# Three ScalarE products per row for q, k and the small tile of v, and row 0 of the convolution on VectorE alone

## The edit

In stage 1, rows 1 to 31 of k0, q0 and k_rest get a third product on ScalarE (tap 2) with an adding DMA of its own, so VectorE takes six taps; in stage 2 v_rest does so from row 2 on, and v0 keeps two. The third product is written over the second, so it waits until the second has been added. In row 0 of stage 1 VectorE takes all nine taps and ScalarE none. The accumulators become rings of three in stage 1 and four in stage 2; ScalarE, and no longer VectorE, waits until one is free. The products have a buffer for each tile (16 slots in place of 8 shared). The bias of k0 is made ahead of the other three. The squares signal after every four slots.

```diff
+PRODUCTS = {m: 2 if m == "v0" else 3 for m in DVE_TILES + STAGE2}
+def products(m, r):
+    if r < 2 and m in STAGE2:
+        return 2
+    return 0 if m in DVE_TILES and r == 0 else PRODUCTS[m]
...
+        product_mem = sb("product_mem", [P, 16, W])
...
+        def conv_of(m, r):
+            if m in STAGE1:
+                return conv[m][r % 3]
+            return conv[m][(r - 1) % 4] if r else conv[RING_OF[m]][(ROWS1 + r) % 3]
...
-            def add_second(m, r):
-                pool.wait_ge(first_made[m], r + 1)
-                pool.wait_ge(second_made[m], r + 1)
-                pool.dma_start(first(m, r), second(m, r), accum_op=ALU.add).then_inc(second_added[m], DMA)
+            def add_product(m, r, n):
+                pool.wait_ge(product_made[m], made(m, r, n))
+                pool.dma_start(conv_of(m, r), product_of[m], accum_op=ALU.add).then_inc(product_added[m], DMA)
...
-            biases(STAGE1, psum[:, 2, :]).then_inc(gn_pe, 1)
-            pe.wait_ge(bias_ready, 2)
+            biases(STAGE1[:1], psum[:, 2, :]).then_inc(gn_pe, 1)
...
+            def product(m, r, n):
+                g, i = first_set(m) + r, NAMES.index(m)
+                act.wait_ge(u_evac, u_count(g, m))
+                if n == 0:
+                    free_conv(m, r)
+                    to = conv_of(m, r)
+                else:
+                    tile, row, last = (m, r, n) if m in STAGE1 or added(m, r, n) > 1 else (RING_OF[m], ROWS1 - 1, PRODUCTS[RING_OF[m]])
+                    if added(tile, row, last) > 1:
+                        act.wait_ge(product_added[tile], DMA * (added(tile, row, last) - 1))
+                    to = product_of[m]
+                act.activation(to, u[m][:, g % 4, :, n:n + W], ACT.Identity, scale=taps[:, i, n:n + 1]).then_inc(product_made[m], 1)
             def begin_products(tiles, r):
                 for m in tiles:
-                    first_tap(m, r)
-                    if m == tiles[0]:
-                        second_tap(m, r)
+                    product(m, r, 0)
+                    product(m, r, 1)
             def end_products(tiles, r):
-                for m in tiles[1:]:
-                    second_tap(m, r)
+                for m in tiles:
+                    for n in range(2, products(m, r)):
+                        product(m, r, n)
...
                 take_u(groups[0])
                 take_pixels("k0", r, (0, 1))
                 if r + 2 < ROWS1:
-                    end_products(DVE_TILES, r + 2)
+                    end_products(DVE_TILES[:1], r + 2)
                 take_u(groups[1])
                 take_pixels("k0", r, (2, 3))
...
+                elif r + 2 < ROWS1:
+                    end_products(DVE_TILES[1:], r + 2)
                 take_u(groups[2])
...
             def tap(m, r, k):
-                if k == FIRST_ON_DVE:
-                    before = first(m, r)
-                    dve.wait_ge(second_added[m], DMA * (r + 1))
...
-                    elif r >= 2:
-                        used(dve, m, r - 2)
+                if k == products(m, r):
+                    if k:
+                        dve.wait_ge(product_added[m], DMA * added(m, r, k - 1))
```

More of the change, by code:

```diff
@@ L71, with tap_count, made, added @@
 RING_OF = {v: k for k, v in USED_BY.items()} | {m: m for m in STAGE1}
[L74 to L80, removed]
 DVE_TILES = ["k0", "q0", "k_rest"]
+PRODUCTS = {m: 2 if m == "v0" else 3 for m in DVE_TILES + STAGE2}
[3 more added lines that the diff above has]
+    return 0 if m in DVE_TILES and r == 0 else PRODUCTS[m]
+def tap_count(m, r, k):
+    return sum(len(TAPS) - products(m, n) for n in range(r)) + k - products(m, r) + 1
+def made(m, r, n):
+    return sum(products(m, i) for i in range(r)) + n + 1
+def added(m, r, n):
+    return sum(products(m, i) - 1 for i in range(r) if products(m, i)) + n
 U_RING = {"k0": 4, "q0": 4, "k_rest": 4, "q_rest": 2}
@@ L206, in conv_preact_core @@
         logits = logits_mem[0:LQ, 0:HEADS * LK].rearrange("p (h n) -> p h n", h=HEADS)
-        junk = [sb(f"junk{n}", [P, OWN, W]) for n in range(2)]
+        junk = sb("junk", [P, OWN, W])
         result = sb("result", [P, 2, OWN, OUT_COLS])
-        second_mem = sb("second_mem", [P, 8, W])
+        product_mem = sb("product_mem", [P, 16, W])
         u_start = {m: PAD * sum(U_RING[n] * SLOTS[n] for n in STAGE1[:i]) for i, m in enumerate(STAGE1)}
@@ L216, in two @@
             return [conv_mem[:, first:first + n], conv_mem[:, first + n:first + 2 * n]]
-        conv = {"k0": two(0, 8), "q0": two(16, 4), "k_rest": two(24, 4), "q_rest": [conv_mem[:, 32:36]] * 2,
-                "v0": two(0, 8) + [conv_mem[:, 24:32]], "v_rest": two(16, 4) + [junk[0][:, :, :]]}
         result_slots = result[:, :, :, :].rearrange("p q s w -> p (q s w)").rearrange("p (s w) -> p s w", w=W)
[L224 to L237, removed]
+        conv = {"k0": two(0, 8) + [result_slots[:, 0:8]], "q0": two(16, 4) + [result_slots[:, 8:12]],
+                "k_rest": two(24, 4) + [logits_mem[:, 0:4 * W].rearrange("p (s w) -> p s w", w=W)],
+                "q_rest": [conv_mem[:, 32:36]] * 3,
+                "v0": two(0, 8) + [conv_mem[:, 24:32], qk_mem[:, 2 * HEADS * W:].rearrange("p (s w) -> p s w", s=8)],
+                "v_rest": two(16, 4) + [conv_mem[:, 32:36], junk[:, :, :]]}
+        product_of = {"k0": product_mem[:, 0:8], "q0": product_mem[:, 8:12], "k_rest": product_mem[:, 12:16],
+                      "v0": product_mem[:, 0:8], "v_rest": product_mem[:, 8:12]}
+        def conv_of(m, r):
+            if m in STAGE1:
+                return conv[m][r % 3]
+            return conv[m][(r - 1) % 4] if r else conv[RING_OF[m]][(ROWS1 + r) % 3]
         k_t = qk_mem[:, 0:2 * C * CHUNKS].rearrange("p (x c s) -> p x c s", x=2, s=CHUNKS)
@@ L289, in conv_preact_core @@
         CONSTS, LATE_CONSTS, EXTRA_COPIES = 6, 3, 12
-        squares = [(m, r) for r in range(ROWS1) for m in STAGE1 if m != "q_rest" or r % 2 == 0]
+        squares = [(m, r, part) for r in range(ROWS1) for m in STAGE1 if m != "q_rest" or r % 2 == 0 for part in range(SLOTS[m] // 4)]
         squared_at = {square: n + 1 for n, square in enumerate(squares)}
@@ L387, in _, with add_products @@
         def _(pool):
-            def add_second(m, r):
-                pool.wait_ge(first_made[m], r + 1)
-                pool.wait_ge(second_made[m], r + 1)
-                pool.dma_start(first(m, r), second(m, r), accum_op=ALU.add).then_inc(second_added[m], DMA)
+            def add_product(m, r, n):
+                pool.wait_ge(product_made[m], made(m, r, n))
+                pool.dma_start(conv_of(m, r), product_of[m], accum_op=ALU.add).then_inc(product_added[m], DMA)
+            def add_products(tiles, r):
+                for n in range(1, max(PRODUCTS[m] for m in tiles)):
+                    for m in tiles:
+                        if n < products(m, r):
+                            add_product(m, r, n)
             def add_out(r):
@@ L399, in add_out @@
                 pool.dma_start(out[:, r], result[:, r % 2], accum_op=ALU.add).then_inc(out_stored[r % 2], DMA)
-            for r in range(ROWS1):
-                for m in DVE_TILES:
-                    add_second(m, r)
+            for r in range(1, ROWS1):
+                add_products(DVE_TILES, r)
             for r in range(2):
-                for m in STAGE2:
-                    add_second(m, r)
+                add_products(STAGE2, r)
             for r in range(ROWS2 + 1):
                 if r + 2 < ROWS2:
-                    for m in STAGE2:
-                        add_second(m, r + 2)
+                    add_products(STAGE2, r + 2)
                 if r == 1:
@@ L429, in _, with biases @@
             pe.wait_ge(weights_scaled, 2)
-            def biases(tiles, bank):
-                for i, m in enumerate(tiles):
+            def biases(tiles, bank, at=0):
+                for i, m in enumerate(tiles, at):
                     n, col, halves = TILES[m]
@@ L509, in to_pixels @@
                             s, half = a, j
-                        mm = pe.transpose(small_bank(f)[:, P * a:P * (a + 1)], conv[m][r % 2][:, s, P * half:P * (half + 1)], ident[:, :])
+                        mm = pe.transpose(small_bank(f)[:, P * a:P * (a + 1)], conv_of(m, r)[:, s, P * half:P * (half + 1)], ident[:, :])
                     mm.then_inc(small_ready, 1)
@@ L654, in take_u @@
                     if g == SETS1 and j == 0:
-                        act.wait_ge(bias_ready, 3)
+                        act.wait_ge(bias_ready, 5)
+                    if g == 0 and m == STAGE1[1] and j == 0:
+                        act.wait_ge(bias_ready, 4)
                     f, t = u_index[g, m, j], g - first_set(m)
@@ L662, in take_u @@
                         else:
[L663 to L666, removed]
+                            tile, row, rows = (RING_OF[m], before, ROWS1) if before < SETS1 else (m, before - SETS1, ROWS2)
+                            if row >= rows:
```

(91 more changed lines are left out.)

66 lines of the change are left out of this document (25 added, 41 removed).

## What the kernel has to compute

```python
x = x + conv(group_norm(x))          # x: (2, 192, 256, 256) f32, 32 groups

def conv(x):                         # 8 heads
    qkv = einsum('oc,bchw->bohw', qkv_w, x)                  # 1x1, 192 -> 576 channels
    qkv = depthwise_conv_3x3(qkv, dw_w, padding='SAME')
    q, k, v = split(qkv, 3, axis=1)                          # per head: (192, pixels of the head)
    q, k = l2norm(q), l2norm(k)
    attn = softmax(einsum('bhcn,bhdn->bhcd', q, k) * temperature)
    return einsum('oc,bchw->bohw', proj_w, einsum('bhcd,bhdn->bhcn', attn, v))
```

## Where the time went without the edit

| what | before |
|---|---|
| median of 3 runs | 1794.88 us |
| the profiled execution: time, span | 1798.37 us, 1796.6 us |
| VectorE (DVE) busy | 1572.0 us, 87% |
| TensorE (PE) busy | 1404.4 us, 78% |
| ScalarE (ACT) busy | 1064.7 us, 59% |
| q0 software_dynamic (the adding DMAs): MB, share of 16 engines | 104.87, 30.3% |
| one tap on DVE, 128x2048 / 128x1024 | 2342 / 1277 ns |
| one product on ACT, 128x2048 / 128x1024 | 1999 / 1153 ns |
| one adding DMA, 1024 KB / 512 KB, issue to landing | 7.5 / 4.6 us |
| chain that ended last | PE 39%, ACT 26%, DMA 14%, DVE 12%, issue 9% |

### Profiler output for the unedited kernel

One profiled execution on the slowest core, in us unless ns is written; L12 is line 12 of the kernel. 1 busy time (PEld: TensorE's weight loads), 2 busy tenths in 40 slices (PEclk: granted clock), 3 DMA queues, 4 the chain that ended last, 5 costly groups with the idle time before them and its releaser, 6 DMA issues.

```text
span 1796.6 us, 25211 instructions; the slowest of 8 cores (1771.5 to 1796.6 us)
## 1 busy us (share of the span) xinstructions
PE 1404.4 (78%) x10058; PEld 775.4 (43%) x10058; DVE 1572.0 (87%) x1143; ACT 1064.7 (59%) x2329; POOL 126.9 (7%) x150
## 2 busy tenths in 40 slices
PE   0002687988988888888988978978977699999986
PEld 0001123454454444444444445435424466556664
DVE  5777396999989999999999999999985899999791
ACT  0000646777777877877877777767575465555431
POOL 0000000000000000000000000000000011111000
PEclk9999998999999999999999999999989799999996
DMA  9997454454544544543633633733464388877662
GB/s 308 333 337 234 126 142 96 116 146 95 123 127 93 144 119 87 159 109 89 166 91 100 173 82 100 181 84 100 135 181 105 87 194 191 183 180 178 131 117 42
DMA packets 40164, 259.78 MB, mean 145 GB/s; under 512 B 7184, under 2 KB 7568, under 8 KB 24176
## 3 DMA queue, kind: packets, MB, share of 16 engines
q0 software_dynamic: 20736, 104.87, 30.3%
q1 hardware_dynamic: 19312, 153.31, 25.6%
HBM read 147.00 MB, written 25.18 MB: 96 GB/s over the span
## 4 chain that ended last, share of the span: by engine, by line
PE 39%; ACT 26%; DMA 14%; DVE 12%; issue 9%; POOLq 0%; POOL 0%; ACTq 0%; SPq 0%; DVEq 0%
PE psum L465 12%; PE psum L488 10%; ACT junk L723 8%; DVE conv_mem L995 8%; DMA result<-second_mem 7%; DMA u_mem<-x_img 7%; PE psum L470 7%; ACT u_mem L679 6%; ACT second_mem L754 5%; PE psum L518 5%; ACT qk_mem L702 3%; ACT result L736 2%; DVE qk_mem L914 2%; PE psum L600 1%; PE psum L585 1%
## 5 line engine op out<-in xcount | busy, mean ns | idle before, releaser
L995 DVE SCALAR_TENSOR_TENSOR conv_mem<-u_mem,taps,conv_mem 128x2048 f32<-128x2048 f32 (+1 forms) x747 | 1208.4, 1688 | 1.2 <-ACT u_mem L679 0.3
L465 PE MATMUL psum<-x_ring,w_main 128*128 128x512 f32 (+1 forms) x1104 | 426.8, 632 | 123.7 <-ACT u_mem L679 108.0
L679 ACT ACTIVATE u_mem<-psum,u_bias 128x512 f32<-128x512 f32 x382 | 241.8, 688 | 220.4 <-PE psum L470 220.4
L465 PEld LDWEIGHTS psum<-x_ring,w_main 128*128 128x128 f32 (+1 forms) x1104 | 132.8, 167 | 298.9 <-ACT u_mem L679 182.2
L470 PE MATMUL psum<-x_ring,w_rest 64*128 64x512 f32 (+1 forms) x1104 | 241.4, 648 | 0.0
L723 ACT ACTIVATE junk<-conv_mem 128x256 f32<-128x256 f32 x576 | 232.1, 425 | 0.2
L488 PE MATMUL psum<-u_mem,pair_diag 128*128 128x512 f32 x384 | 191.2, 652 | 35.3 <-ACT qk_mem L702 35.3
L518 PE MATMUL psum<-qk_mem 128*96 128x192 f32 x1024 | 190.1, 348 | 23.4 <-ACT qk_mem L702 23.4
L518 PEld LDWEIGHTS psum<-qk_mem 128*96 128x96 f32 x1024 | 176.1, 175 | 43.9 <-ACT qk_mem L702 27.2
L754 ACT ACTIVATE second_mem<-u_mem,taps 128x1024 f32<-128x1024 f32 (+1 forms) x114 | 168.6, 1510 | 39.0 <-DMA result<-second_mem 39.0
L510 PEld LDWEIGHTS psum<-ident,conv_mem 128*128 128x128 f32 x1152 | 123.6, 141 | 126.5 <-issue 100.2
(11 more groups left out here) (88 smaller groups left out, 990.5 us busy)
## 6 DMA issues: line engine op xcount, KB each, us to landing
x_ring<-x_k SPq DMA_DIRECT2D x34, 1536.0 KB, 7.2
u_mem<-x_img SPq DMA_DIRECT2D x23, 2048.0 KB, 20.1
result<-second_mem POOLq DMA_DIRECT2D x34, 1024.0 KB, 7.5
x_ring<-x_v SPq DMA_DIRECT2D x18, 1536.0 KB, 8.3
result<-second_mem POOLq DMA_DIRECT2D x34, 512.0 KB, 4.6
logits_mem<-second_mem POOLq DMA_DIRECT2D x32, 512.0 KB, 6.3
qk_mem<-second_mem POOLq DMA_DIRECT2D x14, 1024.0 KB, 11.1
out_dram<-x_own SPq DMA_DIRECT2D x16, 768.0 KB, 7.9
```

Of the source, the lines that this page charges most:

```text
L465: pe.matmul(to, w_main[:, col:col + width], x_ring[:, x_set % 2, s:s + 3:2, :], start=True, stop=False)
L679: ins = act.activation(rows, bank, ACT.Identity, bias=u_bias[:, i:i + 1])
L995: dve.scalar_tensor_tensor(acc, u[m][:, (g + dy) % 4, :, dx:dx + W], taps[:, i, k:k + 1], before, ALU.mult, ALU.add).then_inc(taps_done[m], 1)
```

## On the chip

New time over old: 1.0824, so slower.

The changed kernel takes 1944.23 us (median of 10 runs) against 1794.55 us for the kernel before: the ratio is 1.0824 with a 95% interval of 1.0804 to 1.0844. It is 8% slower. The ratio is taken from the runs in which no die showed a markedly lower granted clock than the other, so it is a little off the quotient of the medians.

What follows compares the result with a forecast made beforehand. The prediction took the loop of TensorE and ScalarE over two banks to pace stage 1, and VectorE stage 2. Stage 1 plus 15 to 40 us, start minus 6, stage 2 minus 8: about plus 12, so 1807 us, range 1782 to 1842.

Steps and rivals of the forecast that it cites:

- VectorE does not set the pace: Stage 1: VectorE works 32.6 of a 34.2 us row, but TensorE and ScalarE wait for each other over the two banks.
- The work put on ScalarE, 4.3 us a row: Stage 1: 2.0 + 1.15 + 1.15 us a row more on ScalarE, most of it falling into its idle time.
- the 15 to 40 us: Stage 1: the net cost forecast over 31 rows, plus 15 to 40 us.
- The doubled traffic: The adding DMAs double, and the DMA share goes from 0.48 to about 0.8.
- the loss in the handing over: Stage 1, ScalarE and TensorE: an estimated 0.5 to 1 us a row lost, a second gap between evacuations being filled.
- a later add costs now and then: Stage 1: with more adding DMAs, an add that lands later costs occasionally; no separate size given.
- k0's add alone, 8.15 us: Stage 1: the chain goes through the product, 8.15 us of DMA and back to ScalarE, which waits every second row.
- the products moved ahead of it: Stage 1, ScalarE: products placed before the wait for k0's add were to fill that wait partly.
- one tap less on a full VectorE: Stage 2: saves up to 1.2 us of 23.9 us a row, until TensorE stops it after about eight rows: minus 8 us.
- the start 6 us: Start of the kernel: a gain of some 6 us, as products no longer stand between the first evacuations.

## Looking back

### Why the prediction was wrong

The prediction was 1807 us, about 0.7% slower, with 1782 to 1842 us as its range; the changed kernel took 1944.23 us, 8.2% slower.

**The main cause.** Each third product is written over the second, so ScalarE must stand until the DMA has added the second, and it works in program order: the evacuations behind the product stand with it, and TensorE behind them for its two banks. ScalarE's waits for such adds went from 39.0 to 197.8 us, and TensorE's waits for ScalarE's evacuations of the 1x1 convolution from 108.0 to 200.2 us. Shown for stage 2: with a spare buffer for v_rest's third product, so that only ScalarE's wait goes and the product, its add and its place stay, the kernel took 1890.72 us instead of 1944.23. Shown for stage 1: with q's and k's third products made at the same places but into a scratch tile, as many bytes added, and two products for v_rest, the stage took 1059.8 us (mean of the four cores whose granted clock was not lowered). With the waits in place and two products for v_rest it took 1153.0 us, with no third products at all 1045.7 us (means of eight cores). So in stage 1 the waits cost 93 us, and the third products' work and adds together 14 us.

**What held.** In stage 1 VectorE does not set the pace; TensorE and ScalarE do, handing each other two banks. VectorE lost 146 us of work and the kernel gained nothing by it: with six taps on VectorE, the third products' work on ScalarE and none of the waits, stage 1 took 1059.8 us, with seven taps and no third products 1045.7 us. The work put on ScalarE, 4.3 us a row, mostly fell into its idle time, as predicted: with that work alone, no third adds and no waits for them, and two products for v_rest, the kernel took 1802.66 us, 1.3% or some 24 us more than with two products everywhere, within the 15 to 40 us that the prediction had put down for stage 1. The doubled traffic did little either: the stage without waits ran at a DMA share of 0.84, and cores at the same granted clock took 1053.6 us with the doubled adds and 1052.9 to 1053.6 us without.

**The step that failed in stage 1.** The prediction put the loss in the handing over at 0.5 to 1 us a row, with "a later add costs now and then". It had taken k0's add alone, 8.15 us, and had laid the products moved ahead of it against that time. But each of the three tiles has such a wait: in a row of the changed kernel they were 1.53, 2.83 and 2.30 us. They came one behind the other, the last evacuation so late that TensorE stood 5.49 us. The row cost 36.5 us instead of 34.2. The right comparison was 33.2 us, the row with the rest of the change and two products, so the third products cost 3.3 us a row on the profiled cores, and 110 us of the kernel's time for q and k (1884.62 us with them, 1774.21 us without, both with two products for v_rest).

**The step that failed in stage 2.** The prediction saw one tap less on a full VectorE, minus 8 us. It priced no wait there at all. The second product of v_rest is made 1.27 us of other work ahead of the third, and its add takes 8.00 us from issue to landing, so ScalarE stood 7.22 us. With two products for v_rest the kernel took 1884.62 us instead of 1944.23: plus 60 us where minus 8 had been put down. This could be read ahead of time from the order in the diff and from the profile of the kernel before. A 512 KB add took 4.6 us there (median) for q0 in stage 1, but v_rest's own, from the third row of stage 2 on, took 12.6 us:

```profile
conv_mem<-junk POOLq DMA_DIRECT2D x14, 512.0 KB, 12.6
```

**The term that was left out.** A TensorE that stands for a bank pays again afterwards. After 5.49 us of idle time four matmuls took 3.78 us at a granted clock of 0.50, the 1.2 GHz level; four others of the same kind in that row took 1.99 us at 1.00, the 2.4 GHz level. TensorE's busy time grew by 46 us with no work added. How much of the loss is this and how much the bare waiting, no run tells apart.

**The gain that was not seen.** The prediction gave the start 6 us. In the changed kernel the first scores begin at 289.5 to 301.8 us on the eight cores, before at 290.8 to 299.1: no gain. The change without its third products is faster than the kernel before, 1774.21 us and a ratio of 0.9879. Its first scores begin at 281.3 to 284.0 us, on average 13 us earlier than before, and its stage 1 is 19 us shorter (1045.7 against 1064.6 us, means of eight cores). Separate buffers took away the 39.0 us of waits for adds that the kernel before had, since q0's second product no longer waits for k0's add. Which part of the change gave how much of this was not tried.

### What to carry to other kernels

Before an instruction is put on an in-order engine that evacuates for another, compare the time from issue to landing of the DMA that it must wait for with the work that stands in its order between that DMA's source and itself: here 8.00 us against 1.27 us. Take the landing time from the same place of the program, not from another tile's. If the DMA is longer, give the data a buffer of its own and let the queue that issues the DMAs do the waiting; here that took back 54 of 60 us with the work and the bytes unchanged. Idle time and busy time say that work fits in; they say nothing on whether it stands still in front of others.

### What was not expected of the hardware

A 512 KB add lands in 8.5 us (median) in the changed kernel, where in stage 1 of the kernel before it took 4.6 and 6.3 us. The doubled traffic looks like the reason, but it is not needed for it. With two products everywhere, half the adds in stage 1 and a DMA share of 0.54 between 700 and 1000 us, a 512 KB add took still longer:

```profile
conv_mem<-product_mem POOLq DMA_DIRECT2D x54, 512.0 KB, 10.2
result<-product_mem POOLq DMA_DIRECT2D x11, 512.0 KB, 10.4
logits_mem<-product_mem POOLq DMA_DIRECT2D x10, 512.0 KB, 12.8
```

Both kernels make each tile's second product right behind its first. In a row of stage 1 of the kernel with two products everywhere GpSimd issued the three adds at 632.78, 634.86 and 636.94 us; the kernel before issued k0's at 605.23 us and the other two at 615.17 and 616.20. Adds issued close behind one another land late: that is argued from these rows, no run changed the spacing alone. And late adds cost nothing by themselves: with two products everywhere ScalarE never stood for one, and the kernel took 1774.21 us.

In the changed kernel one add landed 14.30 us after issue, when two other adds were ahead of it and a 1536 KB load of x was issued at the same time. The row of its chain, and a window that holds the last 3.6 us of that add (columns as above):

```profile
606.69 14.30 DMA logits_mem<-product_mem
```
```profile
617.40:622.80 5.40, 0.00 (x0) 0.00 (x0) 0.00 (x0) 2.88 (x4) 1.15 (x2) 0.79 1.04 234
```

The DMA share is 1.04 in this window while ScalarE waits, and 0.73 as the mean of 300 us of the stage. How much shorter the waits would be with less traffic is open: no run left the waits in and took the traffic away.

And moving the third products later, to places that looked idle, gained nothing (1952.51 us against 1944.23). Between 310 and 1300 us ScalarE's waits for adds fell by 32.9 us, but its waits for TensorE rose from 102.1 to 152.5 us, and TensorE's waits for ScalarE stayed at 160 us, with the shares of the transposes and of the convolution of the row pairs up by 25.6 and 23.3 us and that of the 1x1 convolution down by 49.1 us. The two engines hand banks to each other, so a wait taken from one place of the loop came back at another.
